# Graph attention on one core: band factors and band products cut in two by row blocks, the first part made during the second sweep over the adjacency matrix

### What does this kernel compute?

```python
def _gat_head(h, node_adj, edge_adj, W, a):
    hW = h @ W
    hp = (node_adj > 0) @ hW
    hm = (node_adj < 0) @ hW
    e_plus = leaky_relu(concatenate([hp, hm], axis=1) @ a, 0.2)[:, 0]
    e_minus = leaky_relu(concatenate([hm, hp], axis=1) @ a, 0.2)[:, 0]
    att = where(edge_adj > 0, e_plus[None, :], NEG_INF)
    att = where(edge_adj < 0, e_minus[None, :], att)
    att = softmax(att, axis=1)
    return att * edge_adj @ hW
...
node_adj_norm = edge_adj_norm = adj without its diagonal
node_support = node_adj_norm @ h
edge_output = gru(node_support, h, ...)
edge_support = sum of _gat_head(h, node_adj_norm, edge_adj_norm, gat_W[i], gat_a[i]) for 3 heads / 3
node_output = gru(edge_support, h, ...)
```

### What was edited?

- In the first sweep's end, the first tile of the second sweep is masked before the sums are taken out; its `support` starts piece by piece as ScalarE frees each 512 columns of `NS`.
- After the fourth tile of the second sweep TensorE turns the first 14 blocks of edge scores into columns. VectorE makes the band factors of these 14 row blocks in ten pieces, one after the masks of each of ten tiles; ScalarE has their exponential.
- At the second sweep's end TensorE does band products for 4 blocks of results, then the columns of the last 12 blocks, then products for 4 further blocks, each over the first 14 row blocks. `edge_program` is gone; its test sits at the end of `spmm_program`.
- In `bands_program` TensorE does the other 18 blocks of results over the first 14 row blocks while VectorE makes the factors of the last 12, and then all 26 over the last 12. All 676 products are still made, adding up in PSUM across the two programs.
- The logarithms come in groups of 12 and 14 blocks, and the spread has four banks.

```diff
@@ -23,7 +23,10 @@
 BANDS, BAND, LOW = 12, 140.0, -280.0
 HIGH = LOW + BANDS * BAND
 BCOLS = HEADS * BANDS
-HALVES = [(0, 16), (16, 10)]
+HALVES = [(0, 12), (12, 14)]
+FIRST_ROWS = 14
+SOONER = [(12, 16), (0, 4)]
+LATER = [(4, 12), (16, 26)]
 AHEAD = 2
 LN2 = 0.6931471805599453
 
@@ -209,6 +212,71 @@
                  first + at + 1, at == 0, 1, None) for at, row in enumerate(rows)]
 
 
+def columns(v, step, T, j0, nb, src, wide, flag):
+
+    cols, rows = slice(j0 * EROWS, (j0 + nb) * EROWS), slice(j0 * HEADS, (j0 + nb) * HEADS)
+    x, y, low, high = T["Ecol"][:, cols], T["EcolN"][:, cols], wide[0], wide[1]
+    ep = T["ep"][:, rows]
+    step(v.tensor_copy(x, src))
+    step(v.scalar_tensor_tensor(x, x, ALPHA, x, ALU.mult, ALU.max))
+    v.tensor_scalar(y, x, -1.0, None, ALU.mult)
+    plus = x.rearrange("p (b e) -> p b e", e=EROWS)[:, :, 0:HEADS]
+    step(v.tensor_copy(ep.rearrange("p (b h) -> p b h", h=HEADS), plus))
+    yield
+    v.tensor_scalar(low, ep, LOW, None, ALU.is_lt)
+    step(v.tensor_scalar(high, ep, HIGH, None, ALU.is_ge))
+    step(v.tensor_tensor(low, low, high, ALU.max))
+    step(v.tensor_reduce(flag, low, AX, ALU.max))
+    yield
+
+
+def band_factors(v, step, T, j0, nb, value, hot, ge, U, s_z, s_exp, s_u):
+
+    n = nb * HEADS
+    ep = T["ep"][:, j0 * HEADS:(j0 + nb) * HEADS]
+    cube = lambda x: x.rearrange("p (n k) -> p n k", k=BANDS)
+    edge, mid = T["edges"][:, 0:BANDS + 1], T["edges"][:, BANDS + 1:2 * BANDS + 1]
+    ge = ge.rearrange("p (n k) -> p n k", k=BANDS + 1)
+    step(v.tensor_tensor(cube(value), ep.unsqueeze(2).to_broadcast([P, n, BANDS]),
+                         mid.unsqueeze(1).to_broadcast([P, n, BANDS]), ALU.subtract))
+    v.tensor_scalar(value, value, 80.0, -80.0, ALU.min, ALU.max).then_inc(s_z, 1)
+    yield
+    step(v.tensor_tensor(ge, ep.unsqueeze(2).to_broadcast([P, n, BANDS + 1]),
+                         edge.unsqueeze(1).to_broadcast([P, n, BANDS + 1]), ALU.is_ge))
+    yield
+    step(v.tensor_tensor(cube(hot), ge[:, :, 0:BANDS], ge[:, :, 1:BANDS + 1], ALU.subtract))
+    yield
+    v.wait_ge(s_exp, 1)
+    step(v.tensor_tensor(value, value, hot, ALU.mult))
+    yield
+    flat = value.rearrange("p (b c) -> p b c", c=BCOLS)
+    for k in range(PARTS):
+        m = v.tensor_copy(U[:, :, k, :], flat)
+        if k < PARTS - 1:
+            step(m)
+            step(v.tensor_tensor(flat, flat, U[:, :, k, :], ALU.subtract))
+            yield
+    m.then_inc(s_u, 1)
+    yield
+
+
+def band_products(pe, ps, MASK, U, rows, j0, j1):
+
+    for i in range(*rows):
+        c = (i % 4) * PARTS * BCOLS
+        for j in range(j0, j1):
+            m = pe.matmul(ps[:, i // 4, c:c + PARTS * BCOLS], MASK[:, j, i * P:(i + 1) * P],
+                          U[:, j - j0].rearrange("p k c -> p (k c)"), start=(j == 0 and i % 4 == 0),
+                          stop=(j == NB - 1), skip_group_check=True)
+    return m
+
+
+def first_factors(T):
+
+    half = FIRST_ROWS * PARTS * BCOLS // 2
+    return T["XRows"][:, NP - half:NP].bitcast(BF16).rearrange("p (b k c) -> p b k c", k=PARTS, c=BCOLS)
+
+
 def spmm_program(nc, t, T, MASK):
 
 
@@ -221,14 +289,24 @@
         tile = lambda name, shape, dt=F32: ctx.enter_context(nc.sbuf_tensor("a_" + name, shape, dt))
         mm = tile("mm", [P, RING, W], FP8)
         uc, U, Ub = tile("uc", [P, 2, HEADS]), tile("U", [P, NB, EROWS]), tile("Ub", [P, NB, EROWS], BF16)
-        ps = ctx.enter_context(nc.psum_tensor("a_ps", [P, 4 * BANK], F32))
-        pe_e = ctx.enter_context(nc.psum_tensor("a_pe", [P, 4 * BANK], F32))
+        both = T["banks"]
+        ps, pe_e = (both[:, k:k + 4, :].rearrange("p k c -> p (k c)") for k in (0, 4))
+        neg, out = (ctx.enter_context(nc.sbuf_tensor("l_" + n, [P, 2], F32)) for n in ("neg", "out"))
         s_tile = T["s_tile"]
         s_free, s_fix, s_mask, s_sum, s_out, s_dve = map(sem, ("free", "fix", "mask", "sum", "out", "dve"))
         s_tr, s_ht, s_u, s_uc, s_U, s_U3 = map(sem, ("tr", "ht", "u", "uc", "U", "U3"))
...
         block = ctx.enter_context(nc.Block())
         sweeps = [(i, first, nb, tiles(first, nb, i * NB)) for i, (first, nb) in enumerate(SWEEPS)]
         UBANK = 3 * BANK
+        x0 = T["XRows"]
+        n0 = FIRST_ROWS * HEADS
+        COUNT = 128
+        total_out = [4, 7]
+        value, hot, ge = x0[:, 0:n0 * BANDS], x0[:, n0 * BANDS:2 * n0 * BANDS], x0[:, 2 * n0 * BANDS:n0 * (3 * BANDS + 1)]
+        wide = [x0[:, n0 * (3 * BANDS + 1 + k):n0 * (3 * BANDS + 2 + k)] for k in range(2)]
+        U0 = first_factors(T)
 
...
@@ -284,17 +362,45 @@
             v.sem_inc(s_U3, 1)
             for b in todo[2:RING]:
                 masks(b, first, nb)
-            for i, first, nb, todo in sweeps:
-                for b in todo:
-                    if b.n >= RING:
-                        clean(b, first)
-                        masks(b, first, nb)
+            def kept(i, first, nb):
                 v.wait_ge(s_sum, i + 1)
                 for k, (a, w) in enumerate(pieces(nb * P)):
-                    m = v.tensor_copy(E[0:EP, first * P + a:first * P + a + w],
-                                      pe_e[EP * (k % 2):EP * (k % 2) + EP, a:a + w])
-                m.then_inc(s_out, 1)
-            v.wait_ge(s_out, 2 * len(SWEEPS))
+                    v.tensor_copy(E[0:EP, first * P + a:first * P + a + w],
+                                  pe_e[EP * (k % 2):EP * (k % 2) + EP, a:a + w]).then_inc(s_out, 1)
+                v.wait_ge(s_out, total_out[i])
+
+            def first_columns():
+                v.wait_ge(s_col, 1)
+                yield from columns(v, step, T, 0, FIRST_ROWS, ps[:, UBANK:UBANK + FIRST_ROWS * EROWS], wide, out[:, 0:1])
+                step(v.tensor_reduce(neg[0:1, 0:1], E[EW:EW + 1, 0:FIRST_ROWS * P], AX, ALU.max))
+                yield
+                yield from band_factors(v, step, T, 0, FIRST_ROWS, value, hot, ge, U0, s_z, s_exp, s_factor)
+
+            _, first, nb, todo = sweeps[0]
+            for b in todo[RING:]:
+                clean(b, first)
+                masks(b, first, nb)
+            _, later, some, todo = sweeps[1]
+            clean(todo[0], later)
+            masks(todo[0], later, some)
+            kept(0, first, nb)
+            early = first_columns()
+            for k, b in enumerate(todo[1:]):
+                clean(b, later)
+                masks(b, later, some)
+                if k >= 4:
+                    next(early, None)
+            kept(1, later, some)
+            v.tensor_reduce(neg[0:1, 1:2], E[EW:EW + 1, later * P:NP], AX, ALU.max)
+            v.wait_ge(s_col, 2)
+            wide2 = [x[:, 0:some * HEADS] for x in wide]
+            for _ in columns(v, step, T, later, some, pe_e[:, UBANK:UBANK + some * EROWS], wide2, out[:, 1:2]):
+                pass
+            v.sem_inc(s_flag, 1)
+            step(v.tensor_tensor(neg[0:1, 0:1], neg[0:1, 0:1], neg[0:1, 1:2], ALU.max))
+            v.wait_ge(s_count, 1)
+            step(v.tensor_tensor(neg[0:1, 0:1], neg[0:1, 0:1], pe_e[0:1, UBANK + COUNT:UBANK + COUNT + 1], ALU.max))
+            step(v.tensor_scalar(T["signed"][0:1, :], neg[0:1, 0:1], 0.0, None, ALU.is_gt))
 
         @block.scalar
         def _(a):
@@ -303,13 +409,18 @@
                 a.copy(HTR[:, b0 * P:(b0 + nb) * P], pe_e[:, (k % 3) * BANK:(k % 3) * BANK + nb * P]).then_inc(s_ht, 1)
             for i, first, nb, todo in sweeps:
                 a.wait_ge(s_sum, i + 1)
-                a.copy(NS[:, first * P:(first + nb) * P], ps[:, 0:nb * P]).then_inc(s_out, 1)
-            a.wait_ge(s_out, 2 * len(SWEEPS))
+                for at_, w in pieces(nb * P):
+                    a.copy(NS[:, first * P + at_:first * P + at_ + w], ps[:, at_:at_ + w]).then_inc(s_ns, 1)
+                if i == 0:
+                    a.wait_ge(s_z, 1)
+                    a.activation(value, value, ACT.Exp).then_inc(s_exp, 1)
 
...
-            def support(b, nb):
-                for a, w in pieces(nb * P):
+            def support(b, nb, wait=False):
+                for k, (a, w) in enumerate(pieces(nb * P)):
+                    if wait:
+                        pe.wait_ge(s_ns, k + 1)
                     m = pe.matmul(ps[:, a:a + w], H[:, b.row, :], at[:, b.slot, a:a + w],
                                   start=b.start, stop=False, skip_group_check=True)
                 return m
@@ -354,61 +465,49 @@
             for b in todo[0:RING]:
                 pe.wait_ge(s_mask, b.n + 1)
                 edges(b, first, nb).then_inc(s_free, 1)
-            for i, first, nb, todo in sweeps:
-                if i:
-                    pe.wait_ge(s_out, 2 * i)
...
-def edge_program(nc, t, T):
-
-
...
+            def tile(b, first, nb):
+                pe.wait_ge(s_mask, b.n + 1)
+                if b.n % 2:
+                    support(b, nb)
+                    edges(b, first, nb).then_inc(s_free, 1)
+                else:
+                    edges(b, first, nb)
```

(102 more changed lines are left out.)

### Where does the old version spend its time?

The page is one execution under the profiler, slowest core; times in us unless marked ns, Lnnn a source line. Parts: engine busy times, 40 slices in busy tenths (PEclk is TensorE's granted clock), DMA queues, the critical chain, the costliest instruction groups (busy, mean ns, idle before and its releaser), DMA issues. The chain is left out here.

```text
span 1589.1 us, 23184 instructions
## 1 busy us (share of the span) xinstructions
PE 1410.3 (89%) x9608; PEld 714.3 (45%) x9608; DVE 1061.0 (67%) x1503; ACT 658.0 (41%) x578; POOL 101.3 (6%) x109
## 2 busy tenths in 40 slices
PE   4898996699999999999895687898989999899992
PEld 4343346544444444444343343333333333477771
DVE  5565653698888888887277868778686765035654
ACT  3000000576776777677255221343434544443330
POOL 0000000000000000000000000000000003600356
PEclk9899997899999999999996859999999999999996
DMA  4576740423222322310101235000000001111223
GB/s 165 185 254 195 252 139 1 178 86 116 100 86 91 124 86 86 114 58 0 46 0 54 80 75 178 2 2 2 2 1 2 2 1 57 48 54 54 78 85 101
DMA packets 58588, 128.70 MB, mean 81 GB/s; under 512 B 6853, under 2 KB 43757, under 8 KB 54765
## 3 DMA queue, kind: packets, MB, share of 16 engines
q1 hardware_dynamic: 55149, 120.31, 22.8%
q0 software_dynamic: 3328, 6.82, 1.4%
HBM read 109.52 MB, written 13.76 MB: 78 GB/s over the span
## 5 line engine op out<-in xcount | busy, mean ns | idle before, releaser
L659 PE MATMUL m_G<-room,m_hw 128*128 128x512 f32 (+1 forms) x1092 | 441.2, 563 | 6.3 <-DVE room L601 6.3
L659 PEld LDWEIGHTS m_G<-room,m_hw 128*128 128x128 f32 x1092 | 208.1, 191 | 241.3 <-issue 224.8
L1651 DVE TENSOR_REDUCE t_pm<-t_M 128x1 f32<-128x512 f32 (+3 forms) x392 | 232.2, 630 | 99.4 <-PE t_M L1483 62.7
L1608 ACT ACTIVATE t_pt<-t_S 128x2048 f32<-128x2048 f32 (+1 forms) x98 | 166.5, 1699 | 270.5 <-PE t_S L1540 174.0
L1483 PE MATMUL t_M<-KA,QA 96*32 96x512 bf16 (+3 forms) x1568 | 138.6, 376 | 30.0 <-DVE t_pm L1651 25.0
L313 PE MATMUL a_ps<-a_at,H 128*128 128x512 f32 (+1 forms) x364 | 157.9, 587 | 0.0
L601 DVE TENSOR_TENSOR room<-room 128x3328 f32<-128x3328 f32 x42 | 150.8, 3619 | 7.5 <-ACT room L629 4.8
L595 DVE TENSOR_SCALAR room<-NM,Ecol 128x3328 f32<-128x3328 f32 x52 | 101.6, 1953 | 63.3 <-PE m_G L659 62.8
L1483 PEld LDWEIGHTS t_M<-KA,QA 96*32 96x32 bf16 x1568 | 39.0, 96 | 167.2 <-DVE t_pm L1651 144.1
L631 ACT ACTIVATE room<-room 128x3328 f32<-128x3328 f32 x26 | 77.4, 2976 | 80.6 <-DVE room L595 80.6
L1532 PE MATMUL t_S<-Q,K 32*128 32x512 f32 (+3 forms) x880 | 105.9, 561 | 2.2 <-ACT t_pt L1608 1.2
(11 more groups left out here) (291 smaller groups left out, 1741.6 us busy)
## 6 DMA issues: line engine op xcount, KB each, us to landing
a_at<-in_adjT SPq DMA_DIRECT2D x26, 896.0 KB, 4.7
room<-in_adjT SPq DMA_DIRECT2D x14, 1664.0 KB, 6.6
a_at<-in_adjT SPq DMA_DIRECT2D x26, 768.0 KB, 4.3
XR<-in_adjT SPq DMA_DIRECT2D x6, 1664.0 KB, 7.1
H<-in_adjT SPq DMA_DIRECT2D x6, 1664.0 KB, 6.7
e_xt<-xtable SPq DMA_DIRECT2D x15, 256.0 KB, 3.0
ytable<-e_y SPq DMA_DIRECT2D x15, 256.0 KB, 2.4
q_cs<-in_rope SPq DMA_DIRECT2D x1, 3328.0 KB, 10.9
```

The source lines that it names most:

```text
L659: m = pe.matmul(G[:, k, 0:w], hw[:, b % 2, h * C:(h + 1) * C], ys[n % NY][:, c0:c0 + w], start=(n == 0), stop=(n == HEADS * NB - 1), skip_ ...
L1608: a.activation(pt[:, n % 2, :, col:w], S[:, :, col:w], ACT.Exp, scale=float(HD) ** -0.5).then_inc(s_e, 1)
L1651: v.tensor_reduce(pm[:, kc, h, s:s + 1], bank[:, 0:w], AX, ALU.max).then_inc(s_mr, 1)
```

### What were the times without the change?

| what | value |
| --- | --- |
| median of 3 runs | 1595.79 us (1593.08 to 1596.27) |
| profiled execution, its own time | 1590.89 us |
| its span in the profile | 1589.1 us |
| mean granted TensorE clock | 0.94 of full speed |
| PE busy | 1410.3 us (89%) |
| DVE busy | 1061.0 us (67%) |
| ACT busy | 658.0 us (41%) |
| two sweeps, by the timeline | about 50 to 229 us |
| column and band stage, by the timeline | 229 to 303 us |

### Did it help?

The kernel now needs 1.1% less time.

The changed kernel takes 1576.07 us (median of 4 runs, 1574.13 to 1577.1) against 1596.03 us of the kernel before on the same chip; the ratio is 0.9885 with a 95% interval of 0.9865 to 0.9905. On another chip, with six runs, it was 1574.76 against 1592.2 us, a ratio of 0.9891 (0.9873 to 0.9909). The forecast was 16 us.

What follows compares the result with a forecast made beforehand. TensorE was taken to bound the kernel before and after the change. Gains of 22 and 3.7 us less costs of 3.3, 4.7 and 1.5 us gave 16 us faster: likeliest 1579.5 us, range 1573 to 1588.

Steps and rivals of the forecast that it cites:

- The stretch behind the second sweep shrinks by 22 us: From the second sweep's end to the last band product, TensorE needs 37.8 us instead of 59.9: 22 us gained.
- the 37.8 us it was to last: Second sweep's end to last product: products 2.7, columns 3.2, columns and flags 2.7, count and sign 0.9, branch 1.2, products 27.1.
- One tile in the gap at the first sweep's end gives 3.7 us: At the first sweep's end TensorE stands 4.9 us for masks; one tile moved there gives about 3.7 us.
- The columns in the sweep cost 3.3 us: In the second sweep, which TensorE bounds, the first 28 column matmuls cost about 3.3 us, at 0.173 us each or less.
- VectorE's pieces fit; 1.5 us for stalls: In the second sweep, roughly 9 us of factor work fit into VectorE's free time; 1.5 us allowed for stalls.
- the strongest way to slower: In the second sweep, ten late mask handovers idle TensorE some 2 us each and lower its clock: 35 us lost, 1613 us; slower 0.04.
- The tail grows by 4.7 us: After the last product: 12 more transposes (2.1 us), a longer VectorE chain (2.1) and four banks (0.5) cost 4.7 us.

### Why was the prediction right in its sum, and which of its terms missed?

The measured time (1576.07 us, ratio 0.9885) is within 4 us of the forecast of 1579.5 us. **The main cause is that TensorE hardly stands idle any more between the second sweep's end and the last band product (1.7 us instead of 15.9 us), and turns 12 blocks into columns there instead of 26: that stretch went from 59.8 us to 40.7 us in one trace of the changed kernel and 39.4 us in another.** The parts of it, the first two by runs that took them out one after another, the third by comparing the rows of what was left with those of the kernel before:

| part | worth |
| --- | --- |
| 112 products made ahead of the branch (taken out: last product 44.7 us after the sweep) | 4.1 us (5.3 against the second trace) |
| factors of 14 row blocks made in the sweep (taken out as well: 51.1 us) | 6.3 us |
| the rest, not taken apart by a run: about half of the columns earlier (4.8), 12 blocks' factors behind products (3.6), one block boundary less (0.4) | 8.8 us |

The 4.8 us of the columns are no net gain, as the sweep pays for them (below).

Point by point, for the changed kernel's first trace:

- *The stretch behind the second sweep shrinks by 22 us.* It shrank by 19.1 us (20.4 us in the second trace). The failed term is the 37.8 us it was to last. The forecast took every product at 0.048 us and hid the second early group of 56 behind VectorE's flags. In the trace these 56, behind 24 small column matmuls, took 5.22 us at a granted clock of 0.50, outlasted the flags (1.9 us) and held up the count, so that the sign, by which the branch is taken, was known 11.8 us behind the sweep's end, where 8.6 us passed without early products. Put behind the branch, this group cost 1.0 us more than in the one trace and 2.3 us more than in the other, so that making it early still gained something. The first 56 took 2.87 us and the last 564 took 27.5 us (242.55 to 270.04), close to the forecast (2.7 and 27.1).
- *One tile in the gap at the first sweep's end gives 3.7 us.* With this step undone, the second sweep lasted 94.2 us instead of 89.2: 5.0 us. The forecast left out part of the clock: before, the engine stood 4.9 us there and the granted clock was 0.60 over 141 to 147 us; with the change it stands 0.9 us and then 0.7 us, and the clock is 1.00. By the timed medians the kernel without this step gave back more, 8 to 11 us; its one trace shows only the 5.0 us, and the rest stays open.
- *The columns in the sweep cost 3.3 us.* They took 3.29 us, but the tile pair behind them took 7.11 instead of 5.42 us at a clock of 0.70 (158.4 to 164.0 us): 5.0 us together. This term missed the clock. Its 3.3 us for 28 matmuls, like the 3.2 us for the other 24, is also less than the 0.173 us each that it named would give (4.8 and 4.2 us); the traces bear out the smaller sizes (3.29 and 3.32 us). The 5.0 us gained and the 5.0 us given back leave the second sweep as long as it was (89.2 us in both).
- *VectorE's pieces fit; 1.5 us for stalls.* TensorE was busy for 30.00 of 30 us in the middle of the sweep while VectorE rose from 18.3 to 22.3 us. No stall is seen, so the 1.5 us were not needed, and what was named as the strongest way to slower (masks handed over late ten times, TensorE idling and running at the lower clock after each) did not happen.
- *The tail grows by 4.7 us.* It grew by 3.4 us, from 14.8 to 18.2 us (17.0 in the second trace). From the last product to the second group's logarithms it took 1.0 us more than before (forecast 2.1), and from there to the merged program 2.4 us more (forecast 2.6 with the banks). But this is no price that the old groups would have spared, as the forecast had it: with groups of 16 and 10 and five banks put back, the tail was 19.8 us and the kernel took 1579.92 us, against 1574.76 us of the changed kernel on that chip. Products over the last row blocks all come last now, so the first group's sums are complete later. With 16 blocks in it its logarithms ended 4.3 us behind the last product; with 12 they end just in time (270.2 us, last product 270.04).

So 19.1 + 5.0 - 5.0 - 3.4 = 15.7 us is what the merged program starts earlier in that trace (forecast: 22 + 3.7 - 3.3 - 4.7 - 1.5 = 16). That the sum came out is luck: its errors cancel. The timed gains of 17 to 20 us are above it. The execution traced of the kernel before (1590.89 us) was 5.1 us faster than its median of 1596.03 us, and the first one traced of the changed kernel (1577.1 us) was 1.0 us slower than its median, so that these two lie only 13.8 us apart where the medians lie 20.0 us apart. The second trace has 18.1 us for the same stretch, and nothing behind it gains. The rest is scatter between executions, which one trace of the kernel before can't narrow.

The Trainium skill, "TensorE: Matmul & The Clock Gate", part 1, says that the throttled clock is the default and that activity releases it. The trace agrees: 0.50 (1.2 GHz) behind the small column matmuls, 1.00 (2.4 GHz) in runs of dense products. The same part says that how many matmuls run slow at a kernel's start varies between runs of one kernel, with the phase of the throttle at that moment. No run here looks at the start, but in the middle of the changed kernel its two traces differ likewise: the same 56 products took 5.22 us in one and 2.88 us in the other, where then the 252 products behind the branch took 13.94 instead of 12.37 us.

### What carries over to other kernels?

When one engine waits through a chain of small steps, look for work of its own whose inputs can be ready earlier, and split the inputs, not only the work: here half of the factors, made in VectorE's free time inside a sweep, let TensorE work through copies, branch and the other half of the factors. Price work put behind tiny matmuls or waits at both clocks, and ask what queues behind it: a short matmul that others wait for is held up by a filler group ahead of it (here the sign came 3.2 us later than without early products), so the group of 56 earned 1.0 to 2.3 us of its 2.7 us. Work moved out of a stage is gained only if the place it goes to has room for it: the columns moved into a sweep that TensorE bounds cost there (5.0 us) what they saved behind it (4.8 us). And when a long stage is reordered, group sizes that were tuned to the old order have to be looked at again.

### What did the runs show of the hardware beyond what was expected?

- Matmuls of 64 x 6 in f32 keep the engine listed as busy (3.30 of 3.30 us) and the granted clock can fall to 0.50 nevertheless, during or behind them. In the sweep, seven traces with columns there show the loss as all or nothing: 89.1 to 89.2 us in three of them, 87.5 us in three (no early products, factors behind the branch, second group behind the branch), that is 1.7 us, and the seventh took 94.2 us, since its first sweep's end was as before. In that one, and in the three of 89 us, the matmuls behind the columns ran slow.
- In the kernel with the old groups the clock did not fall at all between the second sweep and the last product (2.88, 12.37 and 15.29 us of products), and the stretch took 37.9 us: some 3 us of the 40.7 us are the half clock.
- In the kernel with groups of 16 and 10, a table load on ScalarE takes 1.28 us, and the exponential starts 0.01 us behind it (277.29 and 278.58 us). The Trainium skill, "ScalarE: Activation LUTs", section "What ACT_TABLE_LOAD costs", has 1283 ns for the load itself, which the trace confirms, and adds 1380 ns of drain for a switch; here the load starts 0.02 us behind the copy that ends at 277.27 us, so no such time is seen.
